# Edge sums of a four-layer graph network: every matmul 32 weight columns wide, in alternating groups of array columns; fewer GpSimd operations per node tile

## The edit

The sums of a group are cut differently. Before, 24 matmuls: 4 with 128 weight columns, 4 with 64 (moving 120 columns), and 16 with 32. After, 40 matmuls with 32 weight columns each, 8 of them moving 120 columns and 32 moving 40; consecutive ones go to different quarters of the 128 output partitions, which are different columns of the array. The sum of the vectors' products moves from output partitions 64 to 95 to partitions 96 to 127, and the node weights `w2` (and their making in layer 3) follow.

Per node tile in layer 1, GpSimd did two powers and two products; now it does one power of up to three columns, which covers the first layernorm of tile t and the second of tile t - 1. Layer 0 keeps one power and loses the product. The product that makes the bias goes to ScalarE, the negated mean to VectorE, and several steps of layer 1's tail move by two to four groups. In `node_pass` and `post_l2` six matmuls of 512 columns into a spare bank are added at the third node tile.

```diff
                         def step(i, s, r):              # node_pass; post_l2 has the same with ps[3]
+                            if isinstance(i, int) and i == 2:
+                                warm_up(spare_ps, dst_rel)
...
-        def warm_up(bank):
+        def warm_up(bank, moving=x):
             for _ in range(6):
-                nc.tensor.matmul(bank[:, 0:512], ident[:, :], x[:, 0:512])
+                nc.tensor.matmul(bank[:, 0:512], ident[:, :], moving[:, 0:512])
...
                                 win, W, q, to = win_ps, EDGE_WIN, prod[s2], hot[(s - lag) % H]
-                                sums = [(win[:, 0:W], S0, P, slice(0, 1)), (win[0:SC, W:(1 + XYZ) * W], S1, SC, slice(1, 1 + XYZ)),
-                                        (win[SC:MID, W:2 * W], V0 + 2 * VC, VC, slice(0, 1))]
-                                for at, lo, width, kinds in sums:
-                                    for t in range(TG):
-                                        nc.tensor.matmul(at, q[:, t, lo:lo + width], to[:, t, kinds, :], start=t == 0, stop=t == TG - 1)
-                                for c in range(XYZ):
-                                    lo = V3 + c * VC
-                                    for t in range(TG):
-                                        ins = nc.tensor.matmul(win[SC:MID, 2 * W:3 * W], q[:, t, lo:lo + VC], to[:, t, 1 + c, :],
-                                                               start=c + t == 0, stop=c + t == XYZ + TG - 2)
+                                def add(n, block, t, lo, kind, kinds=1, opens=False):
+                                    return nc.tensor.matmul(win[n * VC:(n + 1) * VC, block * W:(block + kinds) * W],
+                                                            q[:, t, lo:lo + VC], to[:, t, kind:kind + kinds, :],
+                                                            start=opens, stop=True, skip_group_check=True)
+                                for t in range(TG):
+                                    for n in range(2):
+                                        add(n, 1, t, S1 + n * VC, 1, XYZ, opens=t == 0)
+                                for t in range(TG):
+                                    add(3, 2, t, V3, 1, opens=t == 0)
+                                    add(0, 0, t, S0, 0)
+                                    add(3, 2, t, V3 + VC, 2)
+                                    add(1, 0, t, S0 + VC, 0)
+                                    add(3, 2, t, V3 + 2 * VC, 3)
+                                    add(2, 0, t, V0, 0, opens=t == 0)
+                                    add(3, 0, t, V0 + VC, 0)
+                                    ins = add(2, 1, t, V0 + 2 * VC, 0)
                                 ins.then_inc(summed, 1)
...
-                nc.tensor.matmul(whole, self.sums[0:MID, 2, :], self.w2[0:MID, :], start=False, stop=False)
+                nc.tensor.matmul(whole, self.sums[:, 2, :], self.w2[:, :], start=False, stop=False)
...
-        def stream_scale(pool, settled, t, mv, half, scale, bias, rooted):
-            nc.gpsimd.tensor_tensor(scale, mv[:, 1:2], half, ALU.pow).then_inc(rooted, 1)
-            gate(pool, settled, (rooted, 2 * t + 1))
-            nc.gpsimd.tensor_scalar(bias, mv[:, 0:1], scale, -1.0, ALU.mult, ALU.mult).then_inc(rooted, 1)
+            nc.vector.tensor_scalar(minus_mean, mv[:, 0:1], -1.0, None, ALU.mult).then_inc(done, 1)     # in stream_stats
...
+            def set_bias(self, act, bias, minus_mean, scale, count, t):
+                nc.scalar.activation(bias, minus_mean, ACT.Copy, scale=scale).then_inc(count, 1)
+                act.wait_ge(*self.settled)
+                act.wait_ge(count, t + 1)
...
             def pool(self, pool, i, s, r):              # TailL0
                 if (t := tile_of(i, s, r, 0, 4)) is not None:
                     at_least(pool, self.done, (t + 1) * self.KD)
-                    at_least(pool, self.tile_ready, t)
-                    stream_scale(pool, self.settled, t, self.mv, self.half[:, 0:1], self.scales[:, 0:1], self.scales[:, 1:2], self.rooted)
+                    nc.gpsimd.tensor_tensor(self.of(self.scale, t), self.of(self.var, t), self.half[:, 0:1], ALU.pow).then_inc(self.rooted, 1)
...
             def pool(self, pool, i, s, r):              # TailL1
-                if (t := tile_of(i, s, r, 1, 5)) is not None:
-                    sc = self.scales_h
-                    at_least(pool, self.h_done, (t + 1) * self.KH)
-                    at_least(pool, self.tile_ready, 2 * t)
-                    nc.gpsimd.tensor_tensor(sc[:, 0:2], self.v2[:, :], self.half[:, :], ALU.pow).then_inc(self.h_rooted, 1)
-                    gate(pool, self.settled, (self.h_rooted, 2 * t + 1))
-                    nc.gpsimd.tensor_scalar(sc[:, 2:3], self.mv_h[:, 0, 0:1], sc[:, 0:1], -1.0, ALU.mult, ALU.mult).then_inc(self.h_rooted, 1)
-                if (t := tile_of(i, s, r, 2, 4)) is not None:
-                    at_least(pool, self.done, (t + 1) * self.KX)
-                    at_least(pool, self.h_ready, t)
-                    stream_scale(pool, self.settled, t, self.mv, self.half[:, 0:1], self.scales[:, 0:1], self.scales[:, 1:2], self.rooted)
+                t, former = tile_of(i, s, r, 2, 4), tile_of(i, s, r, 2, 5)
+                if t is not None or former is not None:
+                    at = t if t is not None else NT
+                    lo, hi = 0 if t is not None else 1, 3 if former is not None else 1
+                    if t is not None:
+                        at_least(pool, self.done, (t + 1) * self.KX)
+                    if former is not None:
+                        at_least(pool, self.h_done, (former + 1) * self.KH)
+                    nc.gpsimd.tensor_tensor(self.of(self.scale, at, lo, hi - lo), self.of(self.var, at, lo, hi - lo),
+                                            self.half[:, lo:hi], ALU.pow).then_inc(self.rooted, 1)
```

More of the change, by code:

```diff
@@ L372, in node_pass @@
                 ps_v = [psum(ctx, f"{tag}_ps_v{s}", [P, 512]) for s in range(2)]
+                spare_ps = psum(ctx, f"{tag}_spare_ps", [P, 512])
                 zeroed = sem(ctx, f"{tag}_zeroed")
@@ L755, in add_window, with stream_stats @@
                                     ALU.add).then_inc(added, 1)
-        def stream_stats(dve, settled, k, row, stat, mv, done):
+        def stream_stats(dve, settled, k, row, stat, mv, var, minus_mean, done):
             gate(dve, settled, (done, k))
@@ L764, in stream_stats @@
             dve.wait_ge(done, k + 2)
-            nc.vector.tensor_scalar(mv[:, 1:2], mv[:, 1:2], EPS, None, ALU.add).then_inc(done, 1)
-        def stream_scale(pool, settled, t, mv, half, scale, bias, rooted):
-            nc.gpsimd.tensor_tensor(scale, mv[:, 1:2], half, ALU.pow).then_inc(rooted, 1)
-            gate(pool, settled, (rooted, 2 * t + 1))
-            nc.gpsimd.tensor_scalar(bias, mv[:, 0:1], scale, -1.0, ALU.mult, ALU.mult).then_inc(rooted, 1)
+            nc.vector.tensor_scalar(var, mv[:, 1:2], EPS, None, ALU.add).then_inc(done, 1)
+            nc.vector.tensor_scalar(minus_mean, mv[:, 0:1], -1.0, None, ALU.mult).then_inc(done, 1)
         def tile_of(i, s, r, slot, back):
@@ L1083, in make @@
                 self.mv = sbuf(ctx, f"{tag}_tail_mv", [P, 2])
-                self.half = sbuf(ctx, f"{tag}_tail_half", [P, 2])
-                self.scales = sbuf(ctx, f"{tag}_tail_scales", [P, 4])
+                self.half = sbuf(ctx, f"{tag}_tail_half", [P, 3])
+                self.var = sbuf(ctx, f"{tag}_tail_var", [P, NT + 1, 3])
+                self.minus_mean = sbuf(ctx, f"{tag}_tail_minus_mean", [P, NT])
+                self.scale = sbuf(ctx, f"{tag}_tail_scale", [P, NT + 1, 3])
+                self.bias = sbuf(ctx, f"{tag}_tail_bias", [P, NT])
+                self.biased = sem(ctx, f"{tag}_tail_biased")
                 self.coef = sbuf(ctx, f"{tag}_tail_coef", [P, NT])
@@ L1099, in make, with of @@
                 self.more(ctx, tag)
+            def of(self, stat, t, n=0, k=1):
+                return stat[:, ds(t, 1), n:n + k].rearrange("p o k -> p (o k)")
+            def set_bias(self, act, bias, minus_mean, scale, count, t):
+                nc.scalar.activation(bias, minus_mean, ACT.Copy, scale=scale).then_inc(count, 1)
+                act.wait_ge(*self.settled)
+                act.wait_ge(count, t + 1)
             def load_maps(self, sp, scalar_maps, vector_maps):
@@ L1110, in load_last @@
                 sp.wait_ge(self.w_zeroed, 4)
-                for w, rows in ((self.w0, slice(0, SC)), (self.w2, slice(SC, MID))):
-                    sp.dma_start(w[rows, 0:1], A[first][rows, :]).then_inc(self.w_loaded, 16)
-                    sp.dma_start(w[rows, 1:1 + SC], A[scalars][rows, :]).then_inc(self.w_loaded, 16)
+                for w, rows, at in ((self.w0, slice(0, SC), slice(0, SC)), (self.w2, slice(SC, MID), slice(MID, P))):
+                    sp.dma_start(w[at, 0:1], A[first][rows, :]).then_inc(self.w_loaded, 16)
```

(84 more changed lines are left out.)

9 lines of the change are left out of this document (1 added, 8 removed).

## The program it belongs to

```python
h = relu(layernorm(x))                             # ahead of every layer
f_s, f_v = linear(h)                               # per node: 64 scalars, 32 x 3 vectors
w = act(edge_scalars @ Wfc1) ... @ Wfc             # per edge: 192 weights w0 | w1 | w2 | w3
gs, gv = f_s[edge_src], f_v[edge_src]              # gather of 160 floats per edge
y0, y1 = edge_attr[:, 0], edge_attr[:, 1:4]
mid0 = w0 * gs * y0[:, None]                       # (E, 64)
mid1 = w3 * einsum('euc,ec->eu', gv, y1) / sqrt(3) # (E, 32)
mid2 = (w1 * gs)[:, :, None] * y1[:, None, :]      # (E, 64, 3)
mid3 = w2[:, :, None] * gv * y0[:, None, None]     # (E, 32, 3)
ns0, ns1, nv2, nv3 = (segment_sum(m, edge_dst) / sqrt(neighbours) for m in (mid0, mid1, mid2, mid3))
out = linear(concat(ns0, ns1), concat(nv2, nv3))   # per node, then into x
```

## Baseline

| What | Value |
|---|---|
| Time, median of 3 | 6785.55 us |
| Profiled execution | 6788.98 us, span 6784.2 us |
| TensorE (PE) busy | 6308.7 us, 93% |
| VectorE (DVE) busy | 4137.3 us, 61% |
| GpSimd (POOL) busy | 4151.0 us, 61% |
| ScalarE (ACT) busy | 2394.4 us, 35% |
| Sums on PE in the three streams, L941 and L945 | 1440.8 + 618.6 us, 588 groups |
| Gathers of the three streams on POOL, L894 | 2352, busy 2265.8 us, idle ahead of them 1297.1 us |
| Moved in slices of layer 0, layer 1, layer 3 | 120 to 124, 125 to 129, 115 GB/s |
| Moved per group | gathered rows 4 x 128 x 640 B, a hot tile of 320 KB, and small tiles |
| Granted clock in the 32nd and 33rd of 40 slices | 0.5 |

### One profiled run, no edit

How to read it: one execution, slowest core, us unless ns; L and a number is a source line. 1 busy time by engine, 2 the same in 40 slices (tenths; PEclk the granted TensorE clock), 3 DMA queues, 4 the chain that set the end, 5 groups by cost and what they waited for, 6 DMA issues and landing times. The chain is left out here.

```text
span 6784.2 us, 184567 instructions
## 1 busy us (share of the span) xinstructions
PE 6308.7 (93%) x57917; PEld 5093.1 (75%) x57917; DVE 4137.3 (61%) x11232; ACT 2394.4 (35%) x6454; POOL 4151.0 (61%) x4226
## 2 busy tenths in 40 slices
PE   6999999989999987999999999999378799999999
PEld 3788888767878775888888888888277447888887
DVE  5455555534444445888888888888488753333333
ACT  2122222212212124777777777777200121111111
POOL 1677777667777766777777777777000116666665
PEclk9999999989999987999999999999699559999999
DMA  1344444444444443333333333333167014444443
GB/s 60 107 120 122 124 124 122 110 115 129 126 125 129 125 104 82 96 95 95 97 95 95 95 97 95 95 96 96 53 178 201 3 46 114 116 115 115 115 115 97
DMA packets 735219, 719.49 MB, mean 106 GB/s; under 512 B 249050, under 2 KB 594378, under 8 KB 734450
## 3 DMA queue, kind: packets, MB, share of 16 engines
q1 hardware_dynamic: 546930, 396.43, 20.5%
q0 software_dynamic: 188160, 321.38, 19.2%
HBM read 557.59 MB, written 159.75 MB: 106 GB/s over the span
## 5 line engine op out<-in xcount | busy, mean ns | idle before, releaser
L894 POOL DMA_INDIRECT l_edge_g<-node_table,l_edge_idx x2352 | 2265.8, 963 | 1297.1 <-issue 947.7
L941 PEld LDWEIGHTS l_edge_win_ps<-l_edge_hot,l_edge_prod 128*128 128x128 f32 (+2 forms) x14112 | 1312.2, 150 | 215.1 <-issue 173.8
L941 PE MATMUL l_edge_win_ps<-l_edge_hot,l_edge_prod 128*128 128x40 f32 (+2 forms) x14112 | 1440.8, 255 | 32.6 <-DVE sums_T L754 22.0
L959 ACT ACTIVATE l_edge_h<-l_edge_h_ps 128x256 f32<-128x256 f32 (+1 forms) x784 | 342.6, 437 | 2742.6 <-PE l_edge_h_ps L915 2537.1
L1864 POOL DMA_INDIRECT att_g<-node_table,att_ends x784 | 898.4, 1146 | 275.7 <-issue 245.2
L995 DVE TENSOR_TENSOR l_edge_prod<-l_edge_w_ps,l_edge_g 128x512 f32<-128x512 f32 x588 | 406.0, 691 | 960.7 <-PE l_edge_w_ps L922 824.0
L1866 POOL DMA_INDIRECT att_g_dst<-node_table,att_ends x784 | 794.5, 1013 | 239.0 <-issue 238.7
L1886 PE MATMUL att_turn<-ident,sums_T 128*128 128x128 f32 (+1 forms) x4704 | 693.8, 284 | 38.2 <-ACT sums_T L1974 30.3
L754 DVE TENSOR_TENSOR sums_T<-sums_T,l_edge_win_ps 128x160 f32 x588 | 189.2, 322 | 883.0 <-PE l_edge_win_ps L945 793.6
L922 PEld LDWEIGHTS l_edge_w_ps<-l_edge_wo,l_edge_h 64*128 64x128 f32 (+1 forms) x4704 | 502.9, 190 | 287.2 <-issue 284.4
L1974 ACT ACTIVATE sums_T<-att_turn 128x512 f32<-128x512 f32 (+1 forms) x1176 | 662.6, 595 | 116.3 <-PE att_turn L1886 110.1
(11 more groups left out here) (277 smaller groups left out, 9974.3 us busy)
## 6 DMA issues: line engine op xcount, KB each, us to landing
l_edge_hot<-hot_tiles SPq DMA_DIRECT2D x392, 320.0 KB
hot_tiles<-l_edge_hot SPq DMA_DIRECT2D x196, 320.0 KB, 2.3
l_messages<-att_rows SPq DMA_DIRECT2D x196, 320.0 KB
sum_msg<-l_messages SPq DMA_DIRECT2D x196, 320.0 KB, 3.6
l_edge_g<-node_table,l_edge_idx POOLq DMA_INDIRECT x2352
att_ea<-in_edge_attr_T SPq DMA_DIRECT2D x196, 64.0 KB
att_g<-node_table,att_ends POOLq DMA_INDIRECT x784
att_g_dst<-node_table,att_ends POOLq DMA_INDIRECT x784
```

The costliest lines, as they stand in the source:

```text
L894: pool.indirect_dma_start(g[s][:, t, :], None, rows_of, bass.IndirectOffsetOnAxis(idx[s][:, t:t + 1], 0)).then_inc(fetched[s], 16)
L941: nc.tensor.matmul(at, q[:, t, lo:lo + width], to[:, t, kinds, :], start=t == 0, stop=t == TG - 1)
```

## Measured

Run time went down by 6.0%.

The kernel after takes 6372.11 us (median of 8 runs, 6362.78 to 6384.82), the kernel before, beside it, 6779.91 us (8 runs): a ratio of 0.9399, 95% interval 0.9384 to 0.9415. Its profiled execution has a span of 6358.0 us.

The account below looks back on a forecast made before the run. TensorE was taken to bound layers 0 and 3 and GpSimd layer 1, with GpSimd's gathers the limit everywhere after. Savings of 1.87 us x 196 = 367 us, plus perhaps 15 us from warm-ups, gave 6400 us (6290 to 6620).

Parts of the forecast that it names:

- Layer 3: Edge stream of layer 3: TensorE sets the pace before, GpSimd's gathers after; from 6.0 to 5.1 us per group.
- Layer 0: Edge stream of layer 0: TensorE sets the pace before, GpSimd's gathers after; from 5.8 to 5.25 us per group.
- Layer 1: Edge stream of layer 1, paced by GpSimd: one power per tile instead of four operations, 5.77 to 5.35 us per group.
- The sums at 1.9 us: Edge sums on TensorE: 64 passes of 17 ns and 16 of 50 ns per group, weight load hidden; 2.3 us with losses.
- The warm-ups: Added wide matmuls: node passes at 0.5 clock run faster, perhaps 15 us.
- The ways to a smaller gain: Two cases for the edge sums: changing place hides nothing, 6970 us (slower: chance 0.09), or a floor per pass, near 6690 us.
- the change of place hid nothing: Edge sums: 64 passes at 45.5 ns and 16 at 79 ns make 4.2 us per group, 6970 us; slower: chance 0.09.
- A floor of 40 ns per pass: Edge sums: their time stays as it was and only the GpSimd gain is left, near 6690 us; no chance of its own.

Follow-up runs that it names:

- the warm-ups alone: The kernel before with only the added wide matmuls in the node passes and the pass after the attention: 6749.31 us, ratio 0.9958.

## Review

### Why the prediction was right

I had forecast 6400 us (6290 to 6620); 6372 us were measured, 6% less than before.

The main cause: TensorE's time for the edge sums fell from 3.50 to 2.08 us per group of 512 edges on the average of the three streams (from 3.2 to 1.91 us for a burst in layer 3), because consecutive matmuls now go to different quarters of the output partitions (the change of place). With that, TensorE no longer sets the pace in layers 0 and 3, though it stays close (4.85 us per group in layer 3); GpSimd does, whose four gathers per group need 1.25 us each. It was shown by the order alone: the same 40 matmuls per group with those of one place together took 3.77 us per group, and the kernel 6986 us, 3% slower than before. That GpSimd is the new limit was shown by an idle memset of 0.42 us per group on it: in layer 3 it cost nothing before the change and 81 us after, all of its 82 us.

That the sum came out so near is in part luck. The three streams gained 370 us by the profiled executions, and 367 us were forecast; but layer 3 gained 28 us more than its share and layer 1 24 us less.

Point by point:

- **Layer 3, forecast 6.0 to 5.1 us per group, 176 us.** Right, and undersized: 204 us. By the length of the stream a group went from 6.07 to 5.03 us. So about half of the missing 28 us lies in the time before, which I had worked out from bandwidth, and half in the time after, where the gathers run at 4.99 us per group. The new sums alone give 206 us there.
- **Layer 0, forecast 5.8 to 5.25 us per group, 108 us.** Measured 107 us; from 600 to 1000 us the gathers went from 5.80 to 5.26 us per group. It needs both parts: the sums alone give 37 us and the shorter GpSimd tail alone 4 us, because each uncovers the other engine, which stood close behind (an idle memset of 82 us on GpSimd cost 23.5 us in this stream before the change and 86 us after).
- **Layer 1, forecast 82 us, from GpSimd's shorter tail.** The mechanism was right: the sums alone save 2 us, the tail alone 48 us. The size was too large: 59 us together. I had reckoned no wait of GpSimd's own for the tail. There is one: ahead of the one power that is left it now stands idle for 77.4 us until VectorE's statistics of the former tile are there; ahead of the two powers before it was 30.2 us. An idle memset of 82 us on GpSimd adds only 40 us to this stream, and the wait shrinks to 33.7 us, so the other half of the memset went into the wait. The rows are what GpSimd's power waited for (us, times): the two of the kernel before, then the kernel after, then the same with the memset.

```profile
  DVE l_tail_v L1327: 21.9, 6
  DVE l_tail_mv L765: 8.3, 4
```
```profile
  DVE l_tail_var L1348: 77.4, 46
```
```profile
  DVE l_tail_var L1353: 33.7, 13
```

  TensorE's granted clock also falls, from 0.95 to 0.88 of full speed over 1000 us of the stream; what that costs is open.
- **The sums at 1.9 us, taken as 2.3 us with losses, because a change of place hides the weight load.** The 1.9 us was right (1.91 us for a burst at a granted clock of 1.00, 2.08 us on the average), the reason wrong. I read the 53 ns of a pass of 128 columns in the attention as plain streaming. Passes of 512 columns in one place start 0.436 us apart, 0.85 ns per column, twice that. What the change of place brings is that passes overlap; 80 passes at 0.85 ns per column would be 3.8 us, and the kernel with the matmuls of one place together shows 3.77 us. That the wrong reason gave the right time is luck: the attention's passes overlap about as much as the new sums do.
- **The warm-ups, forecast 15 us in the node passes whose granted clock is 0.5.** The wrong passes. These gain 5 us together, which is within the 8 us by which a stretch differs where nothing was changed; the clock falls back and stays at 0.5 to 0.67 in the stretches behind the added matmuls. What gained is the first node pass, which I had left out as its recorded clock is 1.00: 45 us in the whole change, 37 us with the warm-ups alone, which as a kernel were 0.4% faster (0.2% to 0.6%). Its rows show that it ran at the lower speed all the same. Groups by shape of PE, first the kernel before (80 to 160 us, and the last node pass, 5400 to 5560 us, with the clock of its first 100 us), then the kernel after (70 to 120 us):

```profile
L460 PE MATMUL l_ps_t<-ident,l_tile 128*96 128x128 f32 x38 | 16.0, 421 | 0.0
...
L460 PE MATMUL l_ps_t<-ident,l_tile 128*96 128x128 f32 x49 | 20.6, 421 | 29.8 <-ACT l_tile L436 29.8
...
5400.00:5500.00 100.00, 91.95 (x177) 40.30 (x178) 60.28 (x227) 27.83 (x93) 6.12 (x1) 0.50 0.07 22
```
```profile
L463 PE MATMUL l_ps_t<-ident,l_tile 128*96 128x128 f32 x43 | 11.8, 274 | 0.0
```

  The same transposes take 421 ns before and 274 ns after, and the recorded clock of the first 120 us is 1.00 in both. 421 ns is also what they take in the last node pass of before, where the recorded clock is 0.50.
- **The ways to a smaller gain.** If the change of place hid nothing, the sums would take 4.2 us per group and the kernel 6970 us. The kernel with the matmuls of one place together is that case, at 6986 us, but the nearness is in part luck: its sums take 3.77 us, layers 0 and 3 grow by 119 and 128 us, and layer 1, which was to grow as well, doesn't. A floor of 40 ns per pass (6690 us) is excluded: with the place changing a pass takes 24 ns on the average.

### What to carry to other kernels

When an engine looks full, work out from the timeline what the next one needs per turn of the loop: here GpSimd's four gathers of 1.25 us gave layer 3's 4.99 us per group, and where two engines run level, half a change gains little (in layer 0 37 and 4 us alone, 107 us together). The many small matmuls were cheap here only when neighbours went to different places, so their order is worth testing by itself. The limit that follows can be tested with an idle operation on the suspected engine: what it adds to each stage tells who sets the pace there, and what doesn't show has gone into a wait that the timeline names.

### What the runs showed of the hardware

- Float32 passes with 128 weight rows and 32 weight columns take 47 ns on the average in one place and 24 ns when the place changes (3.77 and 1.91 us for 80 passes of 40 or 120 columns).
- An indirect gather of 128 rows of 640 bytes keeps GpSimd for 0.95 us, and the next starts 0.30 us later (641 of them in 800 us of layer 3). In layer 0 the mean is 0.975 us and single ones take up to 1.5 us; why is open. Behind a memset or power between two gathers the pause is 0.16 to 0.19 us.
- The granted clock fell while TensorE was idle. In layer 1 after, behind an idle time of 4.16 us, a burst of 80 passes took 3.39 us instead of 1.91 us; the clock in the stretch of that burst is 0.50, the 1.2 GHz level, and 0.92 in the one ahead of it. TensorE was waiting there for VectorE to add the sums of the group before (1711.32 to 1711.64 us), which stood in VectorE's order behind products that had waited 2.71 us for gathered rows and behind a node tile's statistics. First the timeline, then the stretches (the columns are the engines' busy us, then the clock, the DMA share and GB/s).

```profile
1711.74 3.39 PE L938 MATMUL l_edge_win_ps<-l_edge_hot,l_edge_prod 128*32 128x120 f32 x80 [4.16 <-issue]
...
1718.74 1.91 PE L938 MATMUL l_edge_win_ps<-l_edge_hot,l_edge_prod 128*32 128x120 f32 x80
```
```profile
1706.00:1711.00 5.00, 1.58 (x11) 0.92 (x10) 3.24 (x10) 1.40 (x4) 3.82 (x4) 0.92 0.50 135
1711.00:1716.00 5.00, 4.26 (x84) 4.20 (x85) 3.46 (x14) 0.00 (x0) 3.84 (x5) 0.50 0.33 66
```

- At the start of an execution the recorded clock stood at 1.00 while transposes took 421 ns, as they do later at a recorded 0.50, and not the 274 ns behind the added matmuls. So there durations are to be read, not the clock.
